# Key and value projection: x's high part meets both parts of the weights as one 512-column operand, and the two halves of the bank are added afterwards

## The edit

For each contraction step the two products with x's high part (high x high and high x low) become one matmul whose moving operand has 512 columns, the high and the low weights; it fills the whole bank. The product with x's low part keeps its 256 columns and adds to the left half. ScalarE copies the right half to SBUF (`kv_part`), VectorE adds the left half to it (`sum_kv` into `kv_sum`, one buffer), ScalarE then makes the high part (`high_kv_rest`) and VectorE the low part from `kv_sum`. The bank is free for TensorE after the sum instead of after the low part.

```diff
+            kv_part = kk.sb("kv_part", [P, 256])
+            kv_sum = kk.sb("kv_sum", [P, 256])
...
+            def sum_kv(b, g, t):
+                n = b * 64 + g * 8 + t
+                dve.wait_ge(kv_part_ready, n + 1)
+                if n:
+                    dve.wait_ge(kv_lo_ready, n)
+                dve.tensor_tensor(kv_sum[:], ps[:, n % 3, 0:256], kv_part[:], ALU.add).then_inc(kv_summed, 1)
+
             def low_kv(b, g, t):
                 n = b * 64 + g * 8 + t
-                bank = ps[:, n % 3, :]
+                bank = kv_sum
...
                         if t:
+                            sum_kv(b, g, t - 1)
                             low_kv(b, g, t - 1)
...
             def high_kv(b, g, t):
                 n = b * 64 + g * 8 + t
-                bank = ps[:, n % 3, :]
                 act.wait_ge(kv_main, n + 1)
+                if n:
+                    act.wait_ge(kv_summed, n)
+                act.activation(kv_part[:], ps[:, n % 3, 256:512], ACT.Copy).then_inc(kv_part_ready, 1)
+
+            def high_kv_rest(b, g, t):
+                n = b * 64 + g * 8 + t
+                bank = kv_sum
+                act.wait_ge(kv_summed, n + 1)
...
                         if t:
                             high_kv(b, g, t - 1)
+                            high_kv_rest(b, g, t - 1)
...
                 if n >= 3:
-                    pe.wait_ge(kv_lo_ready, n - 2)
+                    pe.wait_ge(kv_summed, n - 2)
                 for c in range(KT):
-                    mm = product3(pe, ps[:, n % 3, 0:256], act_hi[:, c, t * P:(t + 1) * P], act_lo[:, c, t * P:(t + 1) * P],
-                                  w_view(s, 0)[:, c, :], w_view(s, 1)[:, c, :], c == 0, c == KT - 1)
+                    if c:
+                        pe.matmul(ps[:, n % 3, 0:256], act_lo[:, c, t * P:(t + 1) * P], w_view(s, 0)[:, c, :], start=False, stop=False)
+                    mm = pe.matmul(ps[:, n % 3, :].rearrange("p (a n) -> p a n", a=2), act_hi[:, c, t * P:(t + 1) * P],
+                                   w[:, s, :, c * 256:(c + 1) * 256], start=c == 0, stop=c == KT - 1)
+                    if c == 0:
+                        pe.matmul(ps[:, n % 3, 0:256], act_lo[:, c, t * P:(t + 1) * P], w_view(s, 0)[:, c, :], start=False, stop=False)
                 mm.then_inc(kv_main, 1)
```

More of the change, by code:

```diff
@@ L147, in attention_phase @@
         wp_stored, wp_in = m.sem("wp_stored"), [m.sem(f"wp_in{h}") for h in range(2)]
+        kv_part_ready, kv_summed = m.sem("kv_part_ready"), m.sem("kv_summed")
         kv_main, kv_hi_ready, kv_lo_ready = m.sem("kv_main"), m.sem("kv_hi_ready"), m.sem("kv_lo_ready")
@@ L664, in _ @@
                         if t:
+                            sum_kv(b, g, t - 1)
                             low_kv(b, g, t - 1)
                         elif g:
+                            sum_kv(b, g - 1, TT - 1)
                             low_kv(b, g - 1, TT - 1)
@@ L687, in _ @@
                         side(kv_tick(b, g, t))
+                sum_kv(b, KT - 1, TT - 1)
                 low_kv(b, KT - 1, TT - 1)
@@ L931, in _ @@
                             high_kv(b, g, t - 1)
+                            high_kv_rest(b, g, t - 1)
                         elif g:
                             high_kv(b, g - 1, TT - 1)
+                            high_kv_rest(b, g - 1, TT - 1)
                         if g == 0 and t + 1 < TT:
@@ L947, in _ @@
                 high_kv(b, KT - 1, TT - 1)
+                high_kv_rest(b, KT - 1, TT - 1)
                 for u in range(UNITS):
```

## What the kernel has to compute

```python
qkv = (x @ w_qkv.T).reshape(B, N, 3, C)          # x: layer-normed, 4 x 1024 x 1024
q, k, v = qkv[:, :, 0], qkv[:, :, 1], qkv[:, :, 2]
k = relu(to_heads(k)); v = to_heads(v)
vk = einsum('bhen,bhdn->bhed', v_pad, k)
```

## Where the time went without the edit

| what | value |
|---|---|
| median of 3 runs | 3199.52 us |
| the profiled execution, and its span | 3201.41 us, 3199.6 us |
| TensorE busy | 3113.7 us (97%), 17176 matmuls |
| VectorE, ScalarE busy | 1914.9 us (60%), 974.0 us (30%) |
| 60 to 200 us (batch 0, groups from 1 on): TensorE, VectorE, ScalarE busy | 140.00, 43.33, 42.94 us |
| 500 to 640 us (batch 1, the same): TensorE, VectorE, ScalarE busy | 140.00, 75.80, 51.16 us |
| 450 to 485 us (batch 1, mostly group 0): TensorE, VectorE busy | 32.20, 20.90 us |
| TensorE's transposes of x (L997) waiting for VectorE's low part of x (L461) | 21.2 us in 14 waits, longest 5.3 us |
| VectorE TENSOR_TENSOR of 128x256 (L485) | 0.41 us |
| VectorE TENSOR_TENSOR, 128x128 from PSUM (L469) | 0.28 us |

### Profiler output for the unedited kernel

How to read it: one execution, slowest core, us unless ns; L and a number is a source line. 1 busy time by engine, 2 the same in 40 slices (tenths; PEclk the granted TensorE clock), 3 DMA queues, 4 the chain that set the end, 5 groups by cost and what they waited for, 6 DMA issues and landing times. The chain is left out here.

```text
span 3199.6 us, 43111 instructions
## 1 busy us (share of the span) xinstructions
PE 3113.7 (97%) x17176; PEld 2708.0 (85%) x17176; DVE 1914.9 (60%) x3022; ACT 974.0 (30%) x1718; POOL 431.5 (13%) x253
## 2 busy tenths in 40 slices
PE   7999999999999999999997999999999999999998
PEld 7998789988799978999876888878888888888887
DVE  5236574568855678634764875797667875531111
ACT  3322223322243322322111552255415552111110
POOL 2332121110321102211021000100001000100000
PEclk9999999999999999999998999999999999999999
DMA  7766557655476555677645667776696767755552
GB/s 282 287 248 251 203 183 287 256 218 198 162 276 259 217 210 185 222 279 301 223 143 215 249 230 293 299 263 233 238 348 230 266 243 284 284 212 190 202 193 105
DMA packets 222135, 757.47 MB, mean 237 GB/s; under 512 B 17648, under 2 KB 116208, under 8 KB 170352
## 3 DMA queue, kind: packets, MB, share of 16 engines
q1 hardware_dynamic: 143184, 682.34, 57.6%
q10 hardware_dynamic: 73120, 55.58, 5.2%
q0 software_dynamic: 5632, 16.80, 1.4%
HBM read 578.48 MB, written 188.76 MB: 240 GB/s over the span
## 5 line engine op out<-in xcount | busy, mean ns | idle before, releaser
L59 PE MATMUL att_ps<-att_w,att_act_hi 128*128 128x256 f32 x2048 | 585.7, 286 | 0.0
L60 PE MATMUL att_ps<-att_w,att_act_hi 128*128 128x256 f32 x2048 | 580.8, 284 | 0.0
L61 PE MATMUL att_ps<-att_w,att_act_lo 128*128 128x256 f32 x2048 | 580.4, 283 | 0.0
L59 PE MATMUL att_ps<-att_act_hi,att_w 128*128 128x512 f32 x1024 | 408.8, 399 | 23.9 <-DVE att_x_tok L506 10.0
L59 PE MATMUL mix_o_ps<-mix_down_w,mix_h_hi 128*128 128x512 f32 x1024 | 402.8, 393 | 5.2 <-issue 4.6
L59 PE MATMUL mix_hy_ps<-mix_xT_hi,mix_up_w 128*128 128x512 f32 x1024 | 403.0, 394 | 2.5 <-DVE mix_xT_lo L1712 2.5
L61 PE MATMUL att_ps<-att_act_hi,att_w 128*128 128x512 f32 x1024 | 403.9, 394 | 0.0
L60 PE MATMUL att_ps<-att_act_lo,att_w 128*128 128x512 f32 x1024 | 402.6, 393 | 0.0
L61 PE MATMUL mix_hy_ps<-mix_xT_hi,mix_up_w 128*128 128x512 f32 x1024 | 400.3, 391 | 0.0
L60 PE MATMUL mix_hy_ps<-mix_xT_lo,mix_up_w 128*128 128x512 f32 x1024 | 399.8, 390 | 0.0
L61 PE MATMUL mix_o_ps<-mix_down_w,mix_h_lo 128*128 128x512 f32 x1024 | 399.4, 390 | 0.0
(11 more groups left out here) (213 smaller groups left out, 4946.1 us busy)
## 6 DMA issues: line engine op xcount, KB each, us to landing
mix_up_w<-w_split SPq DMA_DIRECT2D x128, 1024.0 KB, 5.3
mix_down_w<-w_split SPq DMA_DIRECT2D x64, 2048.0 KB, 7.9
att_w<-w_att SPq DMA_DIRECT2D x52, 2048.0 KB, 8.2
w_split<-attk_stage_pair SPq DMA_DIRECT2D x64, 1024.0 KB, 5.0
attk_stage_raw<-w_ffn SPq DMA_DIRECT2D x64, 512.0 KB, 8.8
w_att<-att_w SPq DMA_DIRECT2D x12, 2048.0 KB, 12.1
att_x_tok<-x SPq DMA_DIRECT2D x36, 512.0 KB, 4.8
both_x<-w_kvqp SPq DMA_DIRECT2D x16, 1024.0 KB, 8.4
```

Of the source, the lines that this page charges most:

```text
L59: pe.matmul(out, w_hi, x_hi, start=start, stop=False)
L60: pe.matmul(out, w_hi, x_lo, start=False, stop=False)
L61: return pe.matmul(out, w_lo, x_hi, start=False, stop=stop)
```

## A guess before measuring

The prediction took TensorE, busy 97% of the span, to set the time. A gain of 22 us less 16 us in group 0 made 6 to 7 us less: 3193 us, between 3176 and 3211.

## Timing with the edit

The kernel now needs 0.89% more time.

The change makes the kernel slower: 3227.88 us, the median of 4 runs (3226.73 to 3229.28), against 3200.44 us before (4 runs, 3197.34 to 3202.16). The ratio is 1.0089, with a 95% interval of 1.0074 to 1.0103. The forecast was 3193 us, at most 3211.

What follows compares the result with a forecast made beforehand.

Steps and rivals of the forecast that it cites:

- the longer eviction: In the groups from 1 on, copy, sum and second ScalarE trip should hide: a tile takes about 3 us, VectorE 54% busy.
- The gain of one matmul less: On TensorE, a contraction step falls from 0.358 to 0.346 us: 25 us over 2048 steps, 22 us where TensorE bounds.
- The cost in the first group: In group 0, about four tiles of each batch each take 1.0 us longer (0.41 + 0.6): 16 us over four batches.
- strongest way to the other side: In group 0, VectorE-ScalarE coupling also delays the last tiles: all seven lose 1.2 us, 34 lost against 22 won, 3211 us.

## Afterwards

### Why the prediction was wrong

**The main cause: the sum was put in SBUF, and VectorE then stands still behind GpSimd.** The step that failed: the forecast held that the longer eviction (copy, sum, high part, low part) would hide behind TensorE in the seven groups of weight columns after the first, where VectorE was busy 54% of the time, and put its cost there at nothing. By the starts of TensorE's matmuls, in the profiled executions, these groups took 688.6 us over the four batches with the new matmuls alone and 714.1 us with the changed kernel. The low part of k and v used to read its two operands from PSUM and SBUF; now both are in SBUF, and beside a GpSimd subtraction in SBUF such an operation of 0.29 us took up to 3.55 us, until GpSimd's ended. GpSimd subtracts there to prepare weights: those of the attention in batch 0, those of the feed-forward network (the staging) throughout. With the sum written in place in PSUM, and every handoff between ScalarE and VectorE kept, the kernel took 3206.4 us instead of 3227.9, and the seven groups 694.2 us. More than half of the difference lies in batch 0, where a group takes 24.30 us instead of 25.96. With the sum left in SBUF and GpSimd's staging cut to 32 of 1024 columns it took 3205.3 us, and they took 693.5. Either way some 22 of the 27.4 us are gone, and TensorE's wait for the low part falls from 21.8 us to 4 or 5.

The Trainium skill's "SBUF — State Buffer", section "SBUF: two separate sides", states that VectorE with two SBUF inputs and a GpSimd operation that reads SBUF share a pair of ports under an exclusive lock, and that whichever starts second blocks for the whole of the other's instruction. By that rule, the traces agree in three points: the long operations end with GpSimd's (0.14 to 0.17 us behind it), the sum, with one operand in PSUM, is never held up (46 of them started beside a long GpSimd operation and took 0.38 to 0.43 us), and beside GpSimd's staging cut to 32 columns no low-part operation took more than 0.30 us.

The kernel before already showed it, a few lines from those that were read. Groups of VectorE operations of before, by mean ns:

```profile
L480 DVE TENSOR_TENSOR att_kvb<-att_kvb,att_mask 128x128 f32<-128x128 f32 x32 | 24.5, 764 | 1.1
...
L478 DVE TENSOR_TENSOR att_kvb<-att_ps,att_kvb 128x128 f32<-128x128 f32 x32 | 9.3, 292 | 1.1
```

These are two operations of the same size. The one with an operand in PSUM takes 292 ns, the one with both in SBUF 764 in the mean, because seven of its 32 took 2.45 us beside GpSimd's subtraction for the attention weights. The operation of 128x256 from which the forecast took 0.41 us for the sum has both operands in SBUF too; three of its 32 took 1.84 to 4.60 us, each beside GpSimd. The share of busy time, 54%, could not show this: a blocked operation needs no busy neighbour on its own engine, only one on GpSimd.

**The gain of one matmul less was over-sized.** The forecast took 0.012 us for each step out of the starts of matmuls of 256 and 512 columns in two different stages (0.119 and 0.227 us), 22 us where TensorE sets the pace. The new matmuls alone gave 13.8 us, 0.0077 us for a step of an undisturbed group (24.79 to 24.30 us for 64); the new matmuls of 512 columns came 0.234 us apart, not 0.227. In the changed kernel even this was in good part not collected: the old matmuls with the new evictions took 3229.3 us, 1.4 us more than the changed kernel. In batch 0 a group won 0.14 us of its 0.49, since VectorE set the pace; over the whole profiled execution the new matmuls made TensorE busy 19.8 us less, and idle 13.7 us more. The Trainium skill's "TensorE: Matmul & The Clock Gate", section "Back-to-back issue gap", gives an isolated gap of columns / 2.4 plus 2.5 ns; an estimate from it, with one such constant saved in each of 2048 steps, is 2048 x 2.5 ns = 5 us. The measurement, 13.8 us, decides against it here.

**The cost in the first group was right in mechanism and about right in size.** In group 0 of each batch VectorE has hardly a gap, and TensorE's transposes of x wait for it. The forecast was 0.41 us of sum and 0.6 us of standstill for a tile, four tiles a batch, 16 us in all. The trace shows 0.42 and 0.58 us, and the low parts of x 4.89 us apart instead of 3.89, for two or three tiles of a batch, and a smaller delay for one or two more. With the sum in PSUM, group 0 of the four batches took 155.6 us against 141.5 us with the new matmuls alone: 14.0 us. Moving VectorE's statistics of x into the standstill took 8.0 us of that back (10.8 us in the time of the kernel).

**The sum, as measured.** From the new matmuls alone (3186.4 us) to the new matmuls with the sum in PSUM (3206.4 us) the evictions cost 20.0 us: 14.0 in group 0, and 5.1 in one later group, the last of batch 3 (25.10 to 30.23 us). So 3200.2 - 13.8 (matmuls) + 20.0 (handoffs) + 21.5 (the sum in SBUF, against GpSimd) = 3227.9 us. The terms are differences between kernels that were run one after the other, so they add by construction. The forecast had -22, +16 and 0. Of the 34 us between forecast and result 8 are gain that was not there, 4 are handoffs outside group 0, and 21.5 are this last term; without it the kernel took 3206.4 us, still inside the forecast's range. The forecast's strongest way to the other side, 3211 us, was that the coupling of ScalarE and VectorE also delays the last tiles of group 0. It did not: the last two distances between low parts of x stayed at 7.6 us in sum (7.61 before, 7.63 after, in batch 1). It, too, lacked the term that decided.

**What stays open.** The third term is measured on top of the other two; without the new matmuls it may be smaller, as gain and cost did not add. The 5.1 us in the last group of batch 3 hold one wait of TensorE of 3.55 us, behind VectorE's own 7.00 us for a transfer, and then 6 us at a granted clock of 0.50. With the eviction of before and the new matmuls VectorE stood 6.38 us for the same transfer, the low parts followed it without a handoff, TensorE waited 0.99 us, and the clock stayed at 1.00. How much of the 5.1 us is the handoffs, how much the transfer's own lateness and how much the clock was not separated.

### What to carry to other kernels

Before an operand is moved from PSUM to SBUF, look at what GpSimd does at that time: here a VectorE operation of 0.29 us with both inputs in SBUF cost up to 3.55 us, the rest of GpSimd's instruction, and VectorE's busy share did not tell. Compare, in the profile before, the mean time of operations of the same shape with and without an operand in PSUM; a mean above the shape's usual time is the sign. What such an operation costs depends on when its result is needed: seven of 3.55 us cost nothing where VectorE caught up in time. One matmul less of three at the same number of columns was worth 8 ns each time here, so a change that buys it with two more handoffs for each tile has to be free of cost everywhere else.

### What the runs showed of the hardware that was not expected

- VectorE operations of 0.29 us took 0.41 to 3.55 us when both inputs were in SBUF and GpSimd was in a subtraction of 2.4 to 4.6 us on SBUF; they ended 0.14 to 0.17 us after it. The same operations with one input in PSUM took 0.29 us beside the same GpSimd work.
- Not only operations with two tensors were held up. In the kernel before, a TENSOR_SCALAR of 128x1024 in SBUF (L456) took 0.81 us, and 5.06 us when it started 0.07 us after a GpSimd subtraction of 4.58 us.
- A sum of 128x256 that reads PSUM and SBUF and writes SBUF was not held up: 46 times beside a long GpSimd operation, 0.38 to 0.43 us. Writing to SBUF is then not what blocks.
- A matmul of 512 columns whose moving operand lies in two blocks of 256 columns took 0.234 us from start to start in the mean, one of the queries with a single block 0.227 to 0.230. A step of 512 and 256 columns still took less, 0.352 us in one place of the kernel after, than three of 256 columns, 0.358 us. No run shows whether the two blocks make the difference.
- With the sum in PSUM TensorE stood still 3.55 us, from 1496.9 to 1500.4 us, after 21 us in which it was busy 20.88 us at a granted clock of 1.00. The clock was then 0.50 from 1500 to 1506 us, and a matmul of 512 columns took 0.42 to 0.43 us from start to start.
